# The experts' biases added by a product in PSUM instead of on VectorE

**Profile.** One profiled execution on the slowest core, in us unless ns is written; L12 is line 12 of the kernel. 1 busy time (PEld: TensorE's weight loads), 2 busy tenths in 40 slices (PEclk: granted clock), 3 DMA queues, 4 the chain that ended last, 5 costly groups with the idle time before them and its releaser, 6 DMA issues. The chain is left out here.

```text
span 1662.4 us, 35494 instructions
## 1 busy us (share of the span) xinstructions
PE 1380.9 (83%) x9216; PEld 811.4 (49%) x9217; DVE 1112.2 (67%) x3148; ACT 798.8 (48%) x1731; POOL 715.2 (43%) x1155
## 2 busy tenths in 40 slices
PE   6885983488989999998989999989999995886795
PEld 4664661144545445444454444544544552664573
DVE  6995882466675766667657676676665662888685
ACT  5883661044444444344444444443444452776463
POOL 3774772143433333334343343333433322476475
PEclk9997996599999999999999999999999997998898
DMA  5444650534535336354363353543634522343563
GB/s 190 146 144 138 187 174 29 133 106 105 138 100 144 103 87 158 98 124 120 92 166 96 95 149 108 124 120 83 152 91 111 142 53 78 109 145 116 156 191 104
DMA packets 150806, 203.94 MB, mean 123 GB/s; under 512 B 19898, under 2 KB 125906, under 8 KB 150610
## 3 DMA queue, kind: packets, MB, share of 16 engines
q1 hardware_dynamic: 121170, 117.91, 24.6%
q0 software_dynamic: 28416, 84.19, 19.3%
q10 hardware_dynamic: 1152, 1.07, 0.2%
HBM read 82.71 MB, written 72.13 MB: 93 GB/s over the span
## 5 line engine op out<-in xcount | busy, mean ns | idle before, releaser
L1276 ACT ACTIVATE at_probs<-bank 128x512 f32<-128x512 f32 (+1 forms) x768 | 379.0, 524 | 339.4 <-PE bank L1382 330.8
L1012 POOL TENSOR_SCALAR_AFFINE_SELECT at_probs<-at_probs 128x256 f32<-128x256 f32 x512 | 202.0, 419 | 515.0 <-ACT at_probs L1276 511.1
L1366 PE MATMUL bank<-at_ks_hi,at_qs 96*128 96x128 f16 (+3 forms) x1024 | 283.8, 310 | 76.9 <-DVE at_nmax L1118 40.1
L1380 PE MATMUL bank<-at_qs,at_ks_hi 97*128 97x512 f16 (+3 forms) x1024 | 308.8, 302 | 5.1 <-ACT at_probs L1276 4.0
L1382 PE MATMUL bank<-at_qs,at_ks_lo 96*128 96x512 f16 (+3 forms) x1024 | 282.0, 301 | 0.0
L1368 PE MATMUL bank<-at_maskq,identb 128*128 128x128 bf16 x1024 | 204.7, 225 | 0.0
L1115 DVE TENSOR_REDUCE at_nmax<-bank 128x2 f32<-128x512 f32 x128 | 87.9, 687 | 170.0 <-PE bank L1368 170.0
L1120 DVE TENSOR_REDUCE at_nmax<-bank 128x1 f32<-128x512 f32 x256 | 169.3, 685 | 41.1 <-PE bank L1368 38.9
L1366 PEld LDWEIGHTS bank<-at_ks_hi,at_qs 96*128 96x128 f16 x1024 | 100.8, 99 | 177.0 <-DVE at_nmax L1118 85.9
L697 PE MATMUL bank<-ffn_we,f_sxT 128*128 x576 | 161.7, 405 | 8.9 <-issue 7.2
L300 POOL DMA_INDIRECT routed<-f_rows,f_row_i x128 | 126.6, 989 | 70.3 <-DVE f_row_i L523 37.9
(11 more groups left out here) (142 smaller groups left out, 2283.6 us busy)
## 6 DMA issues: line engine op xcount, KB each, us to landing
f_srow<-routed SPq DMA_DIRECT2D x144, 130.0 KB, 2.2
at_qs<-at_rot_q POOLq DMA_DIRECT2D x64, 256.0 KB, 3.9
at_ks_hi<-at_rot_k_hi POOLq DMA_DIRECT2D x64, 256.0 KB, 5.0
at_ks_lo<-at_rot_k_lo POOLq DMA_DIRECT2D x64, 256.0 KB, 5.7
f_x<-in_x SPq DMA_DIRECT2D x16, 512.0 KB, 4.0
at_x<-x SPq DMA_DIRECT2D x16, 512.0 KB, 5.2
scratch_q<-at_q SPq DMA_DIRECT2D x16, 512.0 KB, 2.8
scratch_k_hi<-at_k_hi SPq DMA_DIRECT2D x32, 256.0 KB, 2.4
```

Source lines behind the costliest of these rows:

```text
L1012: nc.gpsimd.affine_select(out=tiles, in_=tiles, compare_op=ALU.is_ge, fill=0.0, base=0, pattern=[[0, 2], [1, P]], channel_multiplier=-1).t ...
L1276: nc.scalar.activation(probs[:, g % 2, hq, at:at + n], SC[j][:, 0:n], ACT.Exp, scale=SCALE).then_inc(probs_ready, 1)
L1366: nc.tensor.matmul(out[:, k * n:(k + 1) * n], qs[0:KC, slot, i * P:(i + 1) * P], ks_hi[0:KC, slot, 0:n], start=True, stop=False)
L1380: nc.tensor.matmul(SC[j][:, at:at + n], ks_hi[:, slot, keys], qs[:, slot, kt * P:T], start=True, stop=False)
```

**Starting point.**

| what | before |
|---|---|
| median of three runs | 1659.71 us |
| span of the profiled execution | 1662.4 us |
| TensorE matmul busy | 1380.9 us (83%) |
| VectorE busy | 1112.2 us (67%) |
| ScalarE busy | 798.8 us (48%) |
| GpSimd busy | 715.2 us (43%) |
| first pass over the sorted tiles | from 147 us on |
| last scatter of the second pass starts at | 1652.91 us |

**Task.**

```python
x = x + 0.5 * _L0_ffn_ref(_layernorm(x), Wg, bg, We, be)
x = x + _L0_attn_ref(_layernorm(x), ...)
x = x + 0.5 * _L0_ffn_ref(_layernorm(x), Wg, bg, We, be)

def _L0_ffn_ref(x, Wg, bg, We, be):
    probs = softmax(x @ Wg + bg)
    idx = argmax(probs)
    p = probs[idx]
    e_idx = idx % 8
    return relu(x @ We[e_idx] + be[e_idx]) * p
```

**Change tried.** The biases of the gate and of the experts are loaded together (9 rows) and split on VectorE into three bf16 parts. The experts' parts go through a small buffer in HBM into three partitions, a row per part; the broadcast of the biases to 128 partitions is gone. For each sorted tile TensorE first multiplies three rows of ones with the three bias rows of the expert and then adds the two chunks of the product to it in PSUM. ScalarE reads PSUM directly, and VectorE's addition, with its register load of the column, is gone. ScalarE and VectorE get a wait in place of the order that the addition gave.

```diff
-    w = {"wg": sb("wg", [P, DC, D]), "we": sb("we", [P, DC, E * D]), "beb": sb("beb", [P, E * D]),
-         "bg_rows": sb("bg_rows", [3, D], BF16)}
-    for n in ("wg_loaded", "we_loaded", "bg_placed"):
+    w = {"wg": sb("wg", [P, DC, D]), "we": sb("we", [P, DC, E * D]), "bg_rows": sb("bg_rows", [3, D], BF16),
+         "be_rows": sb("be_rows", [3, E * D], BF16)}
...
-                    sp.dma_start(bg_row[:], weights["bg"].rearrange("(o f) -> o f", o=1)).then_inc(bg_loaded, 16)
+                    sp.dma_start(bias[0:1, :], weights["bg"].rearrange("(o f) -> o f", o=1)).then_inc(bias_loaded, 16)
+                    sp.dma_start(bias[1:1 + E, :], weights["be"]).then_inc(bias_loaded, 16)
...
-                    sp.wait_ge(bg_step, 5)
+                    sp.wait_ge(bias_step, 5)
                     for part in range(3):
-                        sp.dma_start(bg_rows[part:part + 1, :], bg3[:, part, :]).then_inc(bg_placed, 16)
+                        sp.dma_start(bg_rows[part:part + 1, :], bias3[0:1, part, :]).then_inc(bg_placed, 16)
+                    for part in range(3):
+                        sp.dma_start(be_parts[part], bias3[1:1 + E, part, :]).then_inc(be_parted, 16)
...
-                    sp.dma_start(beb[:], weights["be"].rearrange("e f -> (e f)").partition_broadcast(P)).then_inc(we_loaded, 16)
+                    sp.wait_ge(be_parted, 16 * 3)
+                    sp.dma_start(be_rows[:], be_parts.rearrange("s e f -> s (e f)")).then_inc(be_placed, 16)
...
-                    act.wait_ge(pre_ready, j + 1)
-                    nc.scalar.activation(act_out[:, k % SHORT, :], pre[:, k % SHORT, :], ACT.Relu,
+                    if not (first and k < SHORT):
+                        act.wait_ge(y_ready, j - SHORT + 1)
+                        act.nop(nofuse=True)
+                    act.wait_ge(product_ready, j + 1)
+                    nc.scalar.activation(act_out[:, k % SHORT, :], product_ps[k % SHORT][:, 0:D], ACT.Relu,
                                          scale=srow[:, k, D + 2:D + 3]).then_inc(act_ready, 1)
...
+                    dve.wait_ge(bias_loaded, 16 * 2)
+                    nc.vector.tensor_copy(bias3[:, 0, :], bias[:]).then_inc(bias_step, 1)
+                    dve.wait_ge(bias_step, 1)
+                    nc.vector.tensor_tensor(bias_rest[:, 0, :], bias[:], bias3[:, 0, :], ALU.subtract).then_inc(bias_step, 1)
+                    dve.wait_ge(bias_step, 2)
+                    nc.vector.tensor_copy(bias3[:, 1, :], bias_rest[:, 0, :]).then_inc(bias_step, 1)
+                    dve.wait_ge(bias_step, 3)
+                    nc.vector.tensor_tensor(bias_rest[:, 1, :], bias_rest[:, 0, :], bias3[:, 1, :], ALU.subtract).then_inc(bias_step, 1)
+                    dve.wait_ge(bias_step, 4)
+                    nc.vector.tensor_copy(bias3[:, 2, :], bias_rest[:, 1, :]).then_inc(bias_step, 1)
...
-                    if first and k == SHORT:
-                        dve.wait_ge(sxT_ps_ready, 1)
+                    if not (first and k < SHORT):
+                        dve.wait_ge(sxT_ps_ready, j - SHORT + 1)
+                        dve.nop(nofuse=True)
                     dve.wait_ge(srow_loaded[k], 16 * (i + 1))
...
-                def add_bias(i, k, first):
-                    j = RING * i + k
-                    column = dve.value_load(column_i[0:1, bass.ds(j, 1)], min_val=0, max_val=(E - 1) * D)
-
-                    dve.wait_ge(product_ready, j + 1)
-                    nc.vector.tensor_tensor(pre[:, k % SHORT, :], product_ps[k % SHORT][:, 0:D], beb[:, bass.ds(column, D)],
-                                            ALU.add).then_inc(pre_ready, 1)
...
-                    add_bias(i, k, first)
...
-                dve.wait_ge(we_loaded, 16 * (DC + 1))
...
-                pe.wait_ge(we_loaded, 16 * (DC + 1))
+                pe.wait_ge(we_loaded, 16 * DC)
+                pe.wait_ge(be_placed, 16)
...
+                    nc.tensor.matmul(product_ps[k % SHORT][:, 0:D], ones[0:3, :], be_rows[:, bass.ds(column, D)],
+                                     start=True, stop=False)
                     for c in range(DC):
                         last = nc.tensor.matmul(product_ps[k % SHORT][:, 0:D], sxT[:, k % SHORT, c, :], we[:, c, bass.ds(column, D)],
-                                                start=c == 0, stop=c == DC - 1)
+                                                start=False, stop=c == DC - 1)
                     last.then_inc(product_ready, 1)
```

More of the change, by code:

```diff
@@ L43, in sb, with ffn_phase @@
         return ctx.enter_context(nc.sbuf_tensor(f"ffn_{n}", shape, dt))
-    w = {"wg": sb("wg", [P, DC, D]), "we": sb("we", [P, DC, E * D]), "beb": sb("beb", [P, E * D]),
-         "bg_rows": sb("bg_rows", [3, D], BF16)}
-    for n in ("wg_loaded", "we_loaded", "bg_placed"):
+    w = {"wg": sb("wg", [P, DC, D]), "we": sb("we", [P, DC, E * D]), "bg_rows": sb("bg_rows", [3, D], BF16),
+         "be_rows": sb("be_rows", [3, E * D], BF16)}
+    for n in ("wg_loaded", "we_loaded", "bg_placed", "be_parted", "be_placed"):
         w[n] = ctx.enter_context(nc.semaphore(f"ffn_{n}"))
     return w
-def ffn_phase(nc, name, psum, const, x_in, x_out, routed, w, weights=None, load_next=None):
+def ffn_phase(nc, name, psum, const, x_in, x_out, routed, be_parts, w, weights=None, load_next=None):
     tokens = x_in.shape[0]
@@ L75, in sem @@
             return ctx.enter_context(nc.semaphore(f"{name}_{n}"))
-        wg, we, beb, bg_rows = w["wg"], w["we"], w["beb"], w["bg_rows"]
+        wg, we, bg_rows, be_rows = w["wg"], w["we"], w["bg_rows"], w["be_rows"]
         w_loaded, we_loaded, bg_placed = w["wg_loaded"], w["we_loaded"], w["bg_placed"]
+        be_parted, be_placed = w["be_parted"], w["be_placed"]
         if weights:
[L80 to L84, removed]
+            bias = sb("bias", [1 + E, D])
+            bias_rest = sb("bias_rest", [1 + E, 2, D])
+            bias3 = sb("bias3", [1 + E, 3, D], BF16)
+            bias_loaded = sem("bias_loaded")
+            bias_step = sem("bias_step")
         ones = sb("ones", [P, P], BF16)
@@ L139, in ffn_phase @@
         sxT = sb("sxT", [P, SHORT, DC, P])
-        pre = sb("pre", [P, SHORT, D])
         act_out = sb("act_out", [P, SHORT, D])
@@ L179, in ffn_phase @@
         product_ready = sem("product_ready")
-        pre_ready = sem("pre_ready")
         act_ready = sem("act_ready")
@@ L1459, in build @@
     x2 = nc.dram_tensor("x2", [N, D], F32, kind="Internal").ap()
+    be_parts = nc.dram_tensor("be_parts", [3, E, D], BF16, kind="Internal").ap()
     routed = nc.dram_tensor("routed", [E * (N + P) + P, ROW], F32, kind="Internal").ap()
@@ L1479, in build @@
         ffn, attention = ffn_weights(nc, ctx), attention_weights(nc, ctx)
-        ffn_phase(nc, "f1", psum, const, a["x"], x1, routed, ffn, weights=a,
+        ffn_phase(nc, "f1", psum, const, a["x"], x1, routed, be_parts, ffn, weights=a,
                   load_next=lambda sp: load_attention_weights(sp, attention, a, rope_table))
         attention_phase(nc, psum, const, x1, x2, attention, scratch)
-        ffn_phase(nc, "f2", psum, const, x2, out, routed, ffn)
+        ffn_phase(nc, "f2", psum, const, x2, out, routed, be_parts, ffn)
 def rope_constants(np):
```

**Forecast.** GpSimd's scatter, at least 1.29 us per tile, was taken as the bound. 1659.7 - 2 (shorter gaps) - 0.8 (earlier first results) + 0.5 (start-up transfers, half-clock product) = 1657.4 us, between 1651 and 1663 us.

**Outcome.** Change in run time: +1.1%.

The kernel became slower: 1677.97 us (median of four runs, 1676.27 to 1684.39) against 1659.19 us for the kernel before in the same comparison; the ratio is 1.0106 with a 95% interval from 1.0075 to 1.0138. The prediction said 1657.4 us, between 1651 and 1663.

What follows compares the result with a forecast made beforehand.

Steps and rivals of the forecast that it cites:

- The price of the product, 0.1 to 0.2 us: TensorE, per sorted tile: estimated extra time for the added product of 256 columns, 0.1 to 0.2 us.
- TensorE's tile would end at 1.18 to 1.28 us: Sorted passes: TensorE's 1.08 us per tile becomes 1.18 to 1.28 us with the product, not above the scatter's 1.29.
- The slower end: Whole kernel slower by over 0.2%, chance 0.19; strongest way there: TensorE takes the pace over, about 1666 us.
- The prediction's strongest rival: TensorE's added product costs 0.25 us or more, weight load exposed; 1.40 us per tile, about 1666 us; slower end's chance 0.19.
- GpSimd's scatter sets the pace: Both sorted passes: scatter of 0.98 us plus 0.30 us before the next, so a tile costs at least 1.29 us.
- The 2 us expected from shorter gaps between the scatters: Both sorted passes: of some 7 us in scatter gaps beyond 0.30 us, 2 us counted as won.
- the full 0.42 us per tile: VectorE's removed operation per sorted tile; its 0.42 us times 144 was not to be had, as GpSimd's floor stays.
- not by 0.4 us: Start of each sorted pass: the first result was to come about 0.4 us sooner, 0.8 us together.

**Why the prediction was wrong.**

The main cause: the added product sums over 3 rows and stands between products of 128 rows, and this costs TensorE 0.41 us per tile, where the same product over 128 rows costs 0.11 us. That makes TensorE the slowest engine, with 1.49 us per tile where a tile took 1.36 us before, and 144 tiles times 0.13 us are 19 us; the median rose by 18.8 us, and the two stretches from first to last scatter grew by 20.3 us together. With the same product over 128 rows, zeros in the others, the kernel took 1663.7 us against 1662.69 us (ratio 1.0002, 0.9986 to 1.0018), and a tile where nothing held TensorE 1.19 us. With a 3-row product added to the old kernel and nothing else changed, it took 1682.35 us (ratio 1.013, 1.01 to 1.0161).

- **The price of the product, 0.1 to 0.2 us, was mis-sized; it measured 0.41 us.** This is the step that failed, and with it the conclusion that TensorE's tile would end at 1.18 to 1.28 us, below the scatter's 1.29. The price was taken from a bf16 product over 128 rows, with its weight load of 99 ns. It is right for 128 rows: 1.19 less 1.08 us is 0.11. With 3 rows three things come on top. The product starts 0.20 us after the second transpose (which starts 0.27 us before the pair's end, at 205.46; the product at 205.66), where it takes 0.11 with 128 rows; the first float32 product starts 0.21 us after it, where 128 rows gave 0.11; and the four float32 products take 1.13 us where they took 1.03. These are three gaps of 0.1 us, each about as long as the bias product's weight load of 0.09 us. The weight loads of the bias product and of the first float32 product start together with their products in the changed kernel, and 0.11 us ahead of them with 128 rows. The data type alone costs nothing (with 128 rows the bf16 product stood between float32 ones too), and a 3-row product with a fixed address and nothing added to its result costs the same.
- **A nearer row stood in the trace before.** The gate has a 3-row product of 512 columns ahead of its float32 products, in the kernel before. Its timeline:

```profile
59.98 0.39 PE L643 MATMUL bank<-ffn_bg_rows,f_ones 3*128 3x512 bf16 x1
60.29 1.99 PE L648 MATMUL bank<-ffn_wg,f_xT 128*128 128x256 f32 x8
```

  512 columns take 0.31 us to the next product here, and 256 columns take 0.21 us in the changed kernel. So 256 columns are 0.10 us and another 0.10 us doesn't depend on the columns. The record of the first of the eight float32 products is 0.48 us long by itself, where later ones have 0.38 us; that is the third gap. Whoever reads this pair has two of the three gaps before the kernel is built, and with them a price of about 0.3 us, above the 0.28 us of room that TensorE had in a tile (1.36 less 1.08).
- **Why it costs that is consistent with one rule.** The Trainium skill, page "TensorEngine Tiling (Array Packing)", section Key Properties, says that "Changing tiling mode (not just tile) drains the TensorE"; its section Available Configurations lists arrangements of 32, 64 and 128 rows. If 3 rows run as the smallest of these, each tile changes the arrangement twice, and the trace fits that rule: there is a gap ahead of the 3-row product, one behind it and one behind the first product of 128 rows, 0.1 us each, and all three are gone with 128 rows. That the array really is rearranged, no record shows; neither 32 nor 64 rows were tried, so why it costs this stays open.
- **The slower end was named, with the right path and too small a price.** The prediction's strongest rival was a price of 0.25 us or more, with an exposed weight load, that lets TensorE take the pace over at 1.40 us per tile and 1666 us. It came to 1.49 us and 1678 us. The 1.40 isn't worked out: 1.08 and 0.25 us are 1.33, and the register load that the rival adds to it isn't needed for the cost.
- **"GpSimd's scatter sets the pace" left SyncE out.** The scatter's 1.29 us was read as the floor and the tile's 1.36 us as the floor plus stray gaps. In the first pass of the kernel before, 48 of 71 steps from scatter to scatter were indeed 1.28 to 1.30 us. But SyncE issued a load only every 1.37 us and hardly ever waited, and its issuing isn't counted as busy. With fixed rows in an unrolled order for these loads the old kernel took 1655.12 us against 1662.59 us (ratio 0.9954, 0.9937 to 0.9971), and most of its scatters followed each other at 1.29 us. So the loads cost the old kernel time. That they paced it throughout isn't shown: from the sixth tile of a pass on, VectorE found its loads landed.
- **The 2 us expected from shorter gaps between the scatters didn't show.** Without the bias product, and with all else of the change, the kernel took 1661.64 us against 1662.69 us (ratio 0.9993, 0.9978 to 1.0007). The interval doesn't exclude a gain of 2 us, but in the profile the two stretches from first to last scatter took 98.4 us each, longer than the 96.5 and 97.3 us before; what was won lay ahead of them. In that kernel the loads did set the pace: VectorE waited 23.5 us of 80 for them, and waited for loads 116 times in both passes, where it did so 10 times before. It traded its work for waits.
- **Right in kind:** that the full 0.42 us per tile wouldn't be had. The first scatter does come sooner after the first load, by 2.8 us in the first pass (13.5 to 10.7 us) and by 1.8 us in the second (12.2 to 10.4 us), and not by 0.4 us; why so much sooner stays open. This and the rest outside of the two stretches bring 5.4 us back between the two profiles, and the 20.3 us in the stretches bury it.

**What to carry to other kernels.**

Price a small TensorE product from a row of a product that sums over as many rows and has the same neighbours, not from one of the same type: among products of 128 rows a product of 3 rows cost 0.41 us and the same product padded with zero rows 0.11 us. Where several engines stand within some per cent of each other, work out the pace of the queue that issues the loads, too, from the starts of its loads: it is in no busy share, and here an engine that was relieved of 0.42 us per tile ended up waiting for it. A new product on an engine with 1.08 us of work in a tile of 1.36 us had 0.28 us of room; check the room against the dearest price, not the likely one.

**What the hardware showed that was not expected.**

- The record of a scatter isn't a fixed price. In the changed kernel it was 0.98 us with 0.51 us idle at 175 us and, from 178 us on, mostly 1.19 us with 0.30 us idle, at the same 1.49 us from start to start; with the bias product over 128 rows it was 1.06 us for 22 of the scatters between 190 and 240 us. In the rows shown the scatter waited for nothing that the profile names. A record that fills the tile is no sign that GpSimd is what bounds it: in the changed kernel TensorE did. What stretches the record stays open.
- With a float32 product of 3 rows and 64 columns per tile instead of the bf16 one, the granted clock stayed at 0.50 (1.2 GHz) for 210 us in which TensorE was busy for 208.79 us. In the changed kernel the mean granted clock was 0.64 from 155 to 160 us and 1.00 from 160 to 235 us, also with TensorE busy throughout. Both came from a stretch with TensorE nearly idle and the clock at 0.50 (140 to 150 us). TensorE's being busy did not bring the clock back in this run, which took 1895.47 us where the kernel before took 1662.69 us and the changed one 1677.97 us in its own comparison; why it differs stays open.
- Weight loads added no time behind a bf16 product of 256 columns, and behind transposes of 128 columns, when all had 128 rows: where nothing held TensorE, each product started 0.11 or 0.22 us after the one before, and the tile took 1.19 us.
